# Routing weights of experts 4 to 16 spread over the partitions through DRAM and multiplied on GpSimd

## The chip, the cores and the metric

The program runs on all 8 cores of one Trainium2 chip. Each core takes 2 of the 16 images and does everything for them; the cores exchange nothing. The metric is the device time of the slowest core, in microseconds (us). A core has TensorE (PE in the profile), VectorE (DVE), ScalarE (ACT), GpSimd (POOL) and SyncE (SP, which issues most DMAs). Each engine runs its own instructions strictly in the order in which they are written, and they wait for each other by semaphores.

## What is computed

Two transformer layers on 141 rows per image (64 patches and 77 text rows) of width 256:

```
h = concat(patches @ W_tok + b, txt)
h = h + attention0(norm(h))            # rotary, softmax, output projection
h = h + experts(norm(h))
h = h + attention1(norm(h))            # q = k = v, no position
h = h + ternary_ffn(norm(h))           # weights rounded to -1, 0, 1; rows to 8 bits

experts(x):
    scores = sigmoid(x @ gate.T)       # 16 experts, 4 groups
    pick 2 groups, in them the best 4 experts by scores + bias
    w = 2.5 * scores[picked] / sum     # 0 for experts not picked
    y = sum_e w[e] * (silu(x @ G_e.T) * (x @ U_e.T)) @ D_e.T
    return y + the same with the shared expert, w = 1
```

The kernel computes all 16 experts for every row and multiplies by w, which is zero where an expert was not picked.

## The kernel before

A core's 2 x 141 = 282 rows are the columns (COLS) of almost every matmul. The change touches three places.

**The expert stage** lies between about 62 and 111 us. Branch 0 is the shared expert, branches 1 to 16 are the experts; a step handles one branch. In step e TensorE does `up_both(e)`: gate and up projections, 12 matmuls of 282 columns, since weights and inputs are split into a high and a low part (`hi_slots` and `low_r`, `x_hi` and `x_lo`) and three products are summed (L897). ScalarE makes the high part of the weights two steps ahead (`high_weights`, L1087), GpSimd the low part by a subtraction over 128x768 (`low_weights`, L497). ScalarE takes silu of the gate (L1174), VectorE multiplies it by the up projection (`branch_product`, L1489, "product" below).

The routing weight of an expert must then be multiplied in on all 128 partitions. Before the change TensorE spreads it: one matmul per expert (`weight_rows`, L908), a one-hot `select` times `w_rows`, which holds the weights as three bfloat16 parts on 48 partitions. VectorE multiplies the product by that row from PSUM (`weighted`, L1495). ScalarE rounds the result to its high part (`high_inter`, L1181), VectorE forms the low part (`low_inter`, L1500), and TensorE does `down(e)`, 6 matmuls (L917).

These stages trail the step: `behind(step, stages)` says which expert's `weighted`, `high_inter`/`low_inter` and `down` (stages 0, 1, 2) are done in a step. The lag is 4 steps for stage 0 at first and shrinks by one at each step of CATCH_UP = [8, 11, 14], where two experts are handled. In the same steps VectorE also works on the weights of the last stage: `clamped` (L1475) and `ternary` (L1482), both over 128x512, whose ScalarE part is `rounded_weights` (L1188). FIRST = 5 is the step in which TensorE transposes the routing weights (`turn_weights`, L924) and ScalarE copies them to `w_rows`.

**The start.** TensorE does 5 filler matmuls (`keep_warm`, L539), spreads the bias rows over the partitions in three parts (L848, L854 is the patch projection), does 6 more fillers, then 6 patch matmuls of 256 columns as `emb0` and `emb1` arrive. A float32 matmul stands in the trace as two instructions.

**ScalarE in the first attention** makes the high weights of branches 0 to 6 in steps 0 to 6 (`high_weights(n)` in `attention`), beside the exponentials.

The loads are all issued at the start by SyncE in a fixed order.

Of the kernel before, what the change touches and what calls it, by code (L numbers as in the profile page):

```python
# [24 lines left out]
P = 128  # L25
D = 256
# [31 lines left out]
WARM = {"start": 5, "emb": 6, "norm0": 9, "norm1": 8, "norm2": 9, "ffn0": 2, "ffn1": 4, "ffn2": 2, "ffn3": 0, "ffn4": 0}  # L58
# [20 lines left out]
FIRST = 5  # L79
# [36 lines left out]

class Chain:
# [14 lines left out]
def fusion_kernel(nc, a, out):  # L132
    ctx = ExitStack()
    with ctx:
# [14 lines left out]
        o_dram = nc.dram_tensor("o_dram", [IMAGES, SEQ * D], F32, kind="Internal").ap()  # L149

# [70 lines left out]
        select = over("select", "emb", [P, EXPERTS, P], BF16, at=4 * 4 * COLS)  # L221
        assert 4 * 4 * COLS + 2 * EXPERTS * P <= 4 * EMB_K * (P + D)
# [3 lines left out]
        w_rows = sb("w_rows", [3 * EXPERTS, COLS], BF16)  # L226
# [8 lines left out]
        w3 = route(T3 * 3 * EXPERTS // 2).bitcast(BF16).rearrange("p (t a e) -> p t a e", t=T3, a=3)  # L235
        choice, kept, chosen, weight, rest = (route(T3 * EXPERTS) for _ in range(5))
# [49 lines left out]
        l_moe = [sem(f"l_moe{g}") for g in range(MOE_LOADS)]  # L286

        s_spread, s_rows = sem("rows_spread"), sem("rows_kept")
        s_set, s_idbf, s_one, s_sel = sem("set"), sem("idbf"), sem("one"), sem("sel")
# [29 lines left out]
        s_quant, s_fchain = sem("f_quant"), sem("f_chain")  # L319
# [13 lines left out]
        def maxima_psum(n):  # L333

            return turned if n < 3 or n == UNITS - 1 else half_psum[(n + 1) // 2 % 2]

# [13 lines left out]
        with nc.Block() as block:  # L350
            @block.sync
            def _(sp):
# [11 lines left out]
                sp.dma_start(w_o0g[:, :, :], a["w_o0g"]).then_inc(l_o0g, 16)  # L364
                for g in range(MOE_LOADS):
                    es = slice(MOE_LOAD * g, min(BRANCHES, MOE_LOAD * (g + 1)))
                    sp.dma_start(moe_raw[:, es, :], a["moe"][:, es, :]).then_inc(l_moe[g], 16)
# [3 lines left out]
                sp.dma_start(w_l1[:, :, :], a["w_l1"]).then_inc(l_l1, 16)  # L371

# [33 lines left out]
            def _(pool):  # L406
# [8 lines left out]
                for part in range(3):  # L415
                    pool.wait_ge(s_sel, part + 1)
                    pool.affine_select(out=one_hot[:, :], in_=one_hot[:, :], compare_op=ALU.not_equal, fill=1.0, base=-EXPERTS * part,
                                       pattern=[[-1, EXPERTS]], channel_multiplier=1).then_inc(s_sel, 1)
                pool.wait_ge(s_sel, 4)
# [65 lines left out]
                for half in range(2):  # L485
                    es = slice(EXPERTS // 2 * half, EXPERTS // 2 * (half + 1))
                    V.tensor_tensor(select[0:3 * EXPERTS, es, :], one_hot[0:3 * EXPERTS, es].unsqueeze(2).broadcast_to([3 * EXPERTS, EXPERTS // 2, P]),
                                    ones[0:3 * EXPERTS, :].unsqueeze(1).broadcast_to([3 * EXPERTS, EXPERTS // 2, P]), ALU.mult).then_inc(s_sel, 1)
# [44 lines left out]
            def _(pe):  # L533
# [324 lines left out]
                keep_warm(2)  # L858
# [42 lines left out]
                def weight_rows(e):  # L901

                    if e == 1:
                        pe.wait_ge(s_wT, TILES)
                        pe.wait_ge(s_sel, 6)
                    if e >= 3:
                        pe.wait_ge(s_in, e - 2)
                    M.matmul(bank[4 + e % 2][:, 0:COLS], select[0:3 * EXPERTS, e - 1, :], w_rows[:, :], start=True, stop=True).then_inc(s_wb, 1)  # L908
# [11 lines left out]
                def turn_weights():  # L920
                    pe.wait_ge(s_inv, 1)
                    for i, t in enumerate(ORDER[1]):
                        pe.wait_ge(s_w, 1)
                        M.transpose(bank[5][:, :].bitcast(BF16)[0:3 * EXPERTS, P * t:P * t + ROWS[t]],  # L924
                                    w3[0:ROWS[t], t, :, :].rearrange("p a e -> p (a e)"), ident_bf[0:ROWS[t], 0:ROWS[t]]).then_inc(s_tw, 1)
# [5 lines left out]
                for e in range(BRANCHES):  # L931
# [5 lines left out]
                    for x in behind(e, 0):  # L937
                        weight_rows(x)
                    for x in behind(e, 2):
                        down(x)  # L940
                for e in range(BRANCHES, LAST_EXPERT_STEP + 1):
                    for x in behind(e, 0):
                        weight_rows(x)
# [92 lines left out]
            def _(act):  # L1036
# [8 lines left out]
                def copy_norm(n):  # L1045

                    for i, t in enumerate(ORDER[n]):
# [55 lines left out]
                def attention(layer):  # L1103
                    for n in range(LAST_STEP + 1):
# [36 lines left out]
                S.activation(ident_bf[:, :], ident, ACT.Copy).then_inc(s_idbf, 1)  # L1141
                copy_norm(0)
# [33 lines left out]
                def high_inter(e):  # L1176

                    act.wait_ge(*((s_in, e) if e else (s_prod, 1)))
# [11 lines left out]
                for e in range(BRANCHES):  # L1190
# [3 lines left out]
                    if e == FIRST:  # L1194
                        for i, t in enumerate(ORDER[1]):
                            act.wait_ge(s_tw, TILES)
                            cols = slice(TCOL[t], TCOL[t] + ROWS[t])
                            S.activation(w_rows[:, cols], bank[5][:, :].bitcast(BF16)[0:3 * EXPERTS, P * t:P * t + ROWS[t]], ACT.Copy).then_inc(s_wT, 1)
# [652 lines left out]
```

## Time and profile before

| | us |
|---|---|
| median of 3 runs | 179.38 (179.22 to 179.9) |
| the profiled execution | 180.13 |
| its span, core 6, the slowest | 178.3 |
| spans of the 8 cores | 176.6 to 178.3 |
| expert stage, steps 8 to 14 | 21.56 (from 79.78 to 101.34) |

The profile shows one execution, on its slowest core. The span goes from the core's first instruction to its last; the rest of the execution's time, 1.8 us here, lies around it. TensorE is the busiest engine by far. In a row of the timeline the first number is the start, the second the time to the end of the last instruction of the row; where instructions overlap, the distance between two starts, here called the pitch, is what one of them costs a busy engine.

### The profile page before, as it was taken

What the parts mean: (1) busy time and instruction counts of PE and PEld (TensorE: products, weight loads), DVE (VectorE), ACT (ScalarE), POOL (GpSimd) and SP (SyncE); (2) the same over time, 40 slices, a digit from 0 to 9 for tenths busy, and PEclk for the clock granted to TensorE, in tenths of its full rate; (3) what the DMA queues carried; (4) which work ended last, traced back from release to release, by engine and by line L of the source; (5) the groups of instructions that cost most, each with busy time, mean ns of one, the idle gap of its engine ahead of it and who ended that gap; (6) DMA issues with size and microseconds to landing.
All of it is one profiled execution on the core that took longest, in us unless ns stands there. A gap on an engine that the chain in (4) does not pass through costs nothing.

```text
span 178.3 us, 3941 instructions; the slowest of 8 cores (176.6 to 178.3 us)
## 1 busy us (share of the span) xinstructions
PE 160.9 (90%) x1505; PEld 126.1 (71%) x1505; DVE 112.6 (63%) x341; ACT 90.1 (51%) x190; POOL 66.7 (37%) x117
## 2 busy tenths in 40 slices
PE   7999999999977998999999998889999996777583
PEld 6498866677755898988988987867677754543362
DVE  1203567567414659679999994766857723569971
ACT  2202225377688984587869533411245452377740
POOL 7944932986500461025756600480200101421000
PEclk9999999999999999999999999999999999999858
DMA  5899999999600000000000000000001031200001
GB/s 108 226 316 325 322 349 332 328 345 327 237 0 2 0 4 0 0 4 2 0 0 0 4 0 2 0 4 0 4 2 19 16 34 34 34 0 4 0 18 47
DMA packets 7888, 15.37 MB, mean 86 GB/s; under 512 B 5020, under 2 KB 5584, under 8 KB 6718
## 3 DMA queue, kind: packets, MB, share of 16 engines
q1 hardware_dynamic: 7543, 14.82, 27.1%
q10 hardware_dynamic: 263, 0.17, 0.5%
q8 instruction: 12, 0.20, 0.5%
q0 software_dynamic: 64, 0.13, 0.3%
q14 instruction: 6, 0.05, 0.1%
HBM read 14.54 MB, written 0.58 MB: 85 GB/s over the span
## 4 chain that ended last, share of the span: by engine, by line
PE 72%; DVE 12%; ACT 7%; issue 4%; SPq 1%; DMA 1%; POOL 1%; ACTq 0%; DVEq 0%; POOLq 0%
PE psum L897 13%; PE psum L917 9%; PE psum L636 6%; PE psum L539 4%; PE psum L669 3%; PE psum L682 3%; PE psum L1005 3%; PE psum L725 3%; PE psum L848 3%; PE psum L593 3%; PE psum L839 2%; PE psum L584 2%; PE psum L604 2%; ACT magnitude L1095 2%; PE psum L908 2%
## 5 line engine op out<-in xcount | busy, mean ns | idle before, releaser
L497 POOL TENSOR_TENSOR low_r<-moe_raw,hi_slots 128x768 fp32r<-128x768 f32 x17 | 31.6, 1870 | 26.5 <-ACT hi_slots L1087 26.5
L897 PE MATMUL psum<-x_split,hi_slots 128*128 128x282 f32 x136 | 29.5, 297 | 0.6 <-DVE products_k_parts L1489 0.5
L897 PEld LDWEIGHTS psum<-x_split,hi_slots 128*128 128x128 f32 x136 | 22.5, 189 | 1.3 <-DVE products_k_parts L1489 0.7
L897 PE MATMUL psum<-x_split,low_r 128*128 128x282 f32 x68 | 19.9, 293 | 0.0
L539 PE MATMUL psum<-ones 128*128 128x128 f32 x98 | 15.8, 313 | 1.0 <-POOL round_c L410 1.0
L1345 DVE TENSOR_REDUCE psum<-psum 128x4 f32<-128x564 f32 x16 | 12.0, 752 | 6.6 <-PE psum L636 6.2
L539 PEld LDWEIGHTS psum<-ones 128*128 128x128 f32 x98 | 14.5, 222 | 2.0 <-POOL round_c L410 1.0
L917 PE MATMUL psum<-inter_split,hi_slots 128*128 128x282 f32 x68 | 15.1, 313 | 0.0
L1061 ACT ACTIVATE pT<-psum 128x564 f32<-128x564 f32 x16 | 10.3, 641 | 9.1 <-PE psum L654 9.1
L1087 ACT ACTIVATE hi_slots<-moe_raw 128x768 fp32r<-128x768 f32 x17 | 14.1, 837 | 0.0
L427 POOL TENSOR_SCALAR rstd<-mean_var 77x1 f32<-77x1 f32 (+1 forms) x12 | 2.3, 195 | 29.9 <-DVE mean_var L1297 29.3
L1475 DVE TENSOR_SCALAR ffn_raw<-ffn_raw 128x512 f32<-128x512 f32 x12 | 13.1, 1102 | 0.0
L897 PEld LDWEIGHTS psum<-x_split,low_r 128*128 128x128 f32 x68 | 12.9, 190 | 0.0
L1174 ACT ACTIVATE silu<-psum 128x282 f32<-128x282 f32 x17 | 6.8, 406 | 11.3 <-PE psum L897 9.7
L917 PEld LDWEIGHTS psum<-inter_split,hi_slots 128*128 128x128 f32 x68 | 10.6, 189 | 2.1 <-DVE inter_split L1500 0.9
L1075 ACT ACTIVATE shift_rows<-psum 64x141 bf16<-64x141 f32 x16 | 4.5, 282 | 12.3 <-PE psum L707 12.2
L917 PE MATMUL psum<-inter_split,low_r 128*128 128x282 f32 x34 | 10.0, 294 | 0.0
L1188 ACT ACTIVATE ffn_raw<-ffn_raw,round_c,w_inv 128x512 f32<-128x512 f32 x12 | 9.7, 808 | 0.4 <-DVE w_inv L1392 0.4
L1377 DVE RECIPROCAL o_den<-psum 128x8 f32<-128x8 f32 x8 | 1.7, 208 | 11.5 <-PE psum L751 11.5
L513 POOL DMA_DIRECT2D xn<-o_dram x2 | 1.3, 632 | 20.3 <-DMA o_dram<-r_out 20.3
L448 POOL TENSOR_TENSOR q_rem<-q_all,consts 128x52 f32<-128x52 f32 x16 | 4.0, 274 | 10.6 <-DVE q_all L1403 5.6
L1067 ACT ACTIVATE pT_rem<-psum 128x282 f32<-128x282 f32 x8 | 3.3, 406 | 8.3 <-PE psum L685 8.3
(224 smaller groups left out, 397.5 us busy)
## 6 DMA issues: line engine op xcount, KB each, us to landing
moe_raw<-in_moe SPq DMA_DIRECT2D x5, 1152.0 KB, 20.0
ffn_raw<-in_ffn SPq DMA_DIRECT2D x3, 1024.0 KB, 31.5
emb<-in_emb SPq DMA_DIRECT2D x2, 576.0 KB, 8.1
w_l<-in_w_l SPq DMA_DIRECT2D x1, 1024.0 KB, 36.0
moe_raw<-in_moe SPq DMA_DIRECT2D x1, 768.0 KB, 27.3
w_attn<-in_w_k SPq DMA_DIRECT2D x1, 512.0 KB, 11.1
w_attn<-in_w_q SPq DMA_DIRECT2D x1, 512.0 KB, 11.3
w_attn<-in_rope SPq DMA_DIRECT2D x1, 282.0 KB, 11.3
```

Source lines behind the costliest of these rows:

```text
L497: V.tensor_tensor(low_r[:, e, :], moe_raw[:, e, :], hi_ring[e % HI_RING].bitcast(F32), ALU.subtract).then_inc(s_wlo, 1)
L539: M.matmul(where[:, 0:P], ones[:, :], ones[:, :], start=True, stop=True)
L593: mm = M.matmul(bank[LATE_BANK[c]][:, 0:COLS], w[:, k, P * c:P * (c + 1)], xT[:, k, :], start=(k == 0), stop=(k == KT - 1))
L636: mm = M.matmul(rows_psum[:, j, SEQ * i:SEQ * (i + 1)], image_cols(q_all[mine, c0 + i, :], b, 0, P), image_cols(keys[mine, c0 + i, :], b, ...
L897: mm = M.matmul(bank[2 * half + e % 2][:, 0:COLS], w[:, cols], x[:, k, :], start=(k == 0 and i == 0), stop=(k == KT - 1 and i == 2))
L917: mm = M.matmul(bank[6 + m][:, 0:COLS], w, x[:, u, :], start=(e == 0 and i == 0), stop=(e == BRANCHES - 1 and i == 2))
L1061: S.activation(pT[:, n % 2, :, :], keys_psum, ACT.Exp).then_inc(s["exp"], 1)
L1087: S.activation(hi_ring[e % HI_RING], moe_raw[:, e, :], ACT.Copy).then_inc(s_whi, 1)
L1174: S.activation(silu[:, e % 2, :], bank[e % 2][:, 0:COLS], ACT.Silu).then_inc(s_silu, 1)
L1188: S.activation(x, x, ACT.Identity, bias=round_c[:, :], scale=w_inv[:, g:g + 1]).then_inc(s_q, 1)
L1345: V.tensor_reduce(raw, rows_psum.rearrange("p g (i k) -> p g i k", i=2), AX.X, ALU.max, negate=True).then_inc(s["mx"], 1)
L1475: V.tensor_scalar(x, x, ROUND - 1.0, ROUND + 1.0, ALU.max, ALU.min).then_inc(s_qc, 1)
```

## The change

* `turn_weights` moves to step 4 (FIRST = 4) and transposes the float32 weights; the three-way bfloat16 split of them on VectorE is gone. `w_rows` is float32 on 16 partitions.
* TensorE spreads only the weights of experts 1 to 3 (ROWS_BY_PE = 3), now by float32 matmuls.
* For experts 4 to 16 SyncE stores `w_rows` to DRAM (`w_dram`), waits for that, and reads it back in four loads (ROW_LOADS) that repeat each row on all 128 partitions (`wide`).
* GpSimd multiplies the products of experts 4 to 16 by these rows, in order between its `low_weights`; VectorE does so only for experts 1 to 3.
* At the start the third part of the bias rows is spread after the first transposes instead of before the patch matmuls, ScalarE copies it instead of VectorE, and the 6 fillers ahead of the patch matmuls become 2 behind that spread, where 2 stood before.
* The high weights of branches 0 to 6 are made one attention step later; the load of `w_o0g` goes behind two loads of expert weights.

```diff
-WARM = {"start": 5, "emb": 6, ...
+WARM = {"start": 5, "emb": 2, ...
-FIRST = 5
+FIRST = 4
+ROWS_BY_PE = 3
+ROW_LOADS = [(4, 6), (6, 9), (9, 13), (13, 17)]
...
                 sp.wait_ge(s_spread, 3)
                 sp.dma_start(w_l1[:, :, :], a["w_l1"]).then_inc(l_l1, 16)
+                sp.wait_ge(s_wT, 1)
+                sp.dma_start(w_dram, w_rows[:, :]).then_inc(st_rows, 16)
+                sp.wait_ge(st_rows, 16)
+                for g, (e0, e1) in enumerate(ROW_LOADS):
+                    sp.dma_start(wide(e0, e1), w_dram[e0 - 1:e1 - 1].unsqueeze(0).broadcast_to([P, e1 - e0, COLS])).then_inc(l_wide[g], 16)
...
-                for e in range(HI_EARLY, BRANCHES):
+                for e in range(HI_EARLY, HI_RING):
                     low_weights(e)
+                def weighted(e):
+                    pool.wait_ge(s_prod, e + 1)
+                    pool.wait_ge(l_wide[row_load(e)], 16)
+                    V.tensor_tensor(prod[e % PROD_RING], prod[e % PROD_RING], wide(e), ALU.mult).then_inc(s_inp, 1)
+                for step in range(HI_RING - AHEAD, LAST_EXPERT_STEP):
+                    if step + AHEAD < BRANCHES:
+                        low_weights(step + AHEAD)
+                    for x in behind(step, 0):
+                        if x > ROWS_BY_PE:
+                            weighted(x)
...
-                for j in range(3):
+                def spread(j):
                     M.matmul(bank[4 + j][:, 0:ROW_CUT[j + 1] - ROW_CUT[j]], ones[0:1, :], one_row[:, ROW_CUT[j]:ROW_CUT[j + 1]],
                              start=True, stop=True).then_inc(s_spread, 1)
-                keep_warm(WARM["emb"])
+                spread(0)
+                spread(1)
...
                 turn_norm(0, range(2))
-                keep_warm(2)
+                spread(2)
+                keep_warm(WARM["emb"])
...
                     for x in behind(e, 0):
-                        weight_rows(x)
+                        if x <= ROWS_BY_PE:
+                            weight_rows(x)
...
-                            if n < HI_EARLY:
-                                high_weights(n)
+                            if 1 <= n <= HI_EARLY:
+                                high_weights(n - 1)
...
                     for x in behind(e, 0):
-                        weighted(x)
+                        if x <= ROWS_BY_PE:
+                            weighted(x)
```

GpSimd in the expert stage. Before, the subtractions of branches 7 to 16 stand in one row:

```order
43 L427 TENSOR_SCALAR rstd<-mean_var 128x1
44 L429 TENSOR_TENSOR rstd<-rstd,expo 128x1
45 L497 TENSOR_TENSOR low_r<-moe_raw,hi_slots 128x768 x10
46 L427 TENSOR_SCALAR rstd<-mean_var 128x1
47 L429 TENSOR_TENSOR rstd<-rstd,expo 128x1
```

And after (`wide_first` and `wide_last` are the rows read back; `products_k_all` and `products_k_parts` hold the products):

```order
45 L521 TENSOR_TENSOR low_r<-moe_raw,hi_slots 128x768 x4
46 L534 TENSOR_TENSOR products_k_all<-products_k_all,wide_first 128x282 x2
47 L521 TENSOR_TENSOR low_r<-moe_raw,hi_slots 128x768
48 L534 TENSOR_TENSOR products_k_all<-products_k_all,wide_first 128x282
49 L521 TENSOR_TENSOR low_r<-moe_raw,hi_slots 128x768
50 L534 TENSOR_TENSOR products_k_all<-products_k_all,wide_first 128x282
```

From step 8 on each subtraction is followed by one multiplication, or by two in the steps of CATCH_UP; after the last subtraction five multiplications are left.

VectorE in the steps around 8, before:

```order
119 L1495 TENSOR_TENSOR products_k_parts<-products_k_parts,psum 128x282
120 L1475 TENSOR_SCALAR ffn_raw<-ffn_raw 128x512
121 L1500 TENSOR_TENSOR inter_split<-products_k_parts,inter_split 128x282
122 L1482 TENSOR_SCALAR ffn_q<-ffn_raw 128x512
123 L1489 TENSOR_TENSOR products_k_parts<-silu,psum 128x282
124 L1495 TENSOR_TENSOR products_k_all<-products_k_all,psum 128x282 x2
```

And after, from the last `weighted` of VectorE (expert 3) on:

```order
118 L1537 TENSOR_TENSOR products_k_parts<-products_k_parts,psum 128x282
119 L1517 TENSOR_SCALAR ffn_raw<-ffn_raw 128x512
120 L1542 TENSOR_TENSOR inter_split<-products_k_parts,inter_split 128x282
121 L1524 TENSOR_SCALAR ffn_q<-ffn_raw 128x512
122 L1531 TENSOR_TENSOR products_k_parts<-silu,psum 128x282
123 L1517 TENSOR_SCALAR ffn_raw<-ffn_raw 128x512
```

The multiplication with an operand in PSUM is gone from a step; clamp, low part and ternary stay in their places.

TensorE at the start, before:

```order
2 L848 MATMUL psum<-w_l,ones 128x512 x2
3 L848 MATMUL psum<-w_l,ones 128x272
4 L539 MATMUL psum<-ones 128x128 x6
5 L854 MATMUL psum<-emb 128x256 x6
6 L550 MATMUL psum<-consts,xn 128x77 x4
7 L539 MATMUL psum<-ones 128x128 x2
```

And after:

```order
2 L885 MATMUL psum<-w_l,ones 128x512 x2
3 L892 MATMUL psum<-emb 128x256 x6
4 L586 MATMUL psum<-consts,xn 128x77 x4
5 L885 MATMUL psum<-w_l,ones 128x272
6 L575 MATMUL psum<-ones 128x128 x2
```

The patch matmuls now come straight after two spreads; the third spread stands between the transposes and the key projections.

## Rows read from the trace of the kernel before

**Rows 1.** The page: its head, and TensorE's line of its first part.
```profile
span 178.3 us, 3941 instructions; the slowest of 8 cores (176.6 to 178.3 us)
...
PE 160.9 (90%) x1505; PEld 126.1 (71%) x1505; DVE 112.6 (63%) x341; ACT 90.1 (51%) x190; POOL 66.7 (37%) x117
```
**Rows 2.** The chain that ended last, in order of time: start, us, what.
```profile
20.51 0.95 PE psum L584 x4
...
98.60 1.56 PE psum L897 x12
100.17 0.34 PE psum L908 x2
...
110.90 0.46 DVE oT L1573
```
**Rows 3.** Busy time by stretch, core 6; instructions in brackets.
```profile
core 6: us, PE busy (x) PEld busy (x) DVE busy (x) ACT busy (x) POOL busy (x), PEclk, DMA share, GB/s
...
79.78:101.34 21.56, 21.52 (x151) 19.01 (x150) 21.23 (x40) 15.98 (x32) 13.63 (x8) 1.00 0.01 1
```
**Rows 4.** Timeline of TensorE, steps 6 and 7: start, us, line, operation, count.
```profile
76.33 0.29 PE L897 MATMUL psum<-x_split,hi_slots 128*128 128x282 f32 x1
76.55 0.41 PE L908 MATMUL psum<-w_rows,select 48*128 48x282 bf16 x2
76.89 0.40 PE L897 MATMUL psum<-x_split,hi_slots 128*128 128x282 f32 x1
...
78.43 0.29 PE L897 MATMUL psum<-x_split,hi_slots 128*128 128x282 f32 x1
78.66 0.29 PE L908 MATMUL psum<-w_rows,select 48*128 48x282 bf16 x1
78.88 0.53 PE L917 MATMUL psum<-inter_split,hi_slots 128*128 128x282 f32 x2
```
**Rows 5.** Timeline of GpSimd; what ended an idle time stands in brackets.
```profile
16.57 2.09 POOL L436 TENSOR_TENSOR h<-h,rows_bc 77x256 f32<-77x256 f32 x3 [0.59 <-DVE xn L1305]
...
64.05 3.63 POOL L497 TENSOR_TENSOR low_r<-moe_raw,hi_slots 128x768 fp32r<-128x768 f32 x2 [3.61 <-ACT hi_slots L1087]
79.20 1.85 POOL L497 TENSOR_TENSOR low_r<-moe_raw,hi_slots 128x768 fp32r<-128x768 f32 x1 [11.51 <-ACT hi_slots L1087]
81.97 1.85 POOL L497 TENSOR_TENSOR low_r<-moe_raw,hi_slots 128x768 fp32r<-128x768 f32 x1 [0.93 <-ACT hi_slots L1087]
...
87.66 2.13 POOL L497 TENSOR_TENSOR low_r<-moe_raw,hi_slots 128x768 fp32r<-128x768 f32 x1 [0.92 <-ACT hi_slots L1087]
```
**Rows 6.** Timeline of VectorE, steps 0 and 8.
```profile
66.88 0.84 DVE L1527 TENSOR_TENSOR route<-consts,route 128x24 f32<-128x24 f32 x1
...
67.97 0.21 DVE L1530 TENSOR_TENSOR route<-route,route 128x48 f32<-128x48 f32 x1
...
79.56 1.77 DVE L1475 TENSOR_SCALAR ffn_raw<-ffn_raw 128x512 f32<-128x512 f32 x1
81.25 0.44 DVE L1500 TENSOR_TENSOR inter_split<-products_k_parts,inter_split 128x282 fp32r<-128x282 f32 x1
81.61 0.41 DVE L1482 TENSOR_SCALAR ffn_q<-ffn_raw 128x512 bf16<-128x512 f32 x1
81.95 0.43 DVE L1489 TENSOR_TENSOR products_k_parts<-silu,psum 128x282 f32<-128x282 f32 x1
```
**Rows 7.** Timelines of VectorE and GpSimd behind the expert stage.
```profile
116.94 1.09 DVE L1482 TENSOR_SCALAR ffn_q<-ffn_raw 128x512 bf16<-128x512 f32 x3
...
116.43 2.18 POOL L436 TENSOR_TENSOR h<-h,rows_bc 77x256 f32<-77x256 f32 x1 [0.52 <-DVE xn L1305]
```
**Rows 8.** Timeline of TensorE at the start, and when the patches' two loads landed.
```profile
3.44 4.68 PE L848 MATMUL psum<-w_l,ones 1*128 1x512 f32 x6
8.06 2.93 PE L539 MATMUL psum<-ones 128*128 128x128 f32 x12
10.78 3.06 PE L854 MATMUL psum<-emb 128*128 128x256 f32 x12
...
DMA to landing us min/median/max: 6.9/8.1/9.4
```
**Rows 9.** Timeline of ScalarE at the end of the first attention.
```profile
47.82 0.41 ACT L1081 ACTIVATE o_raw<-psum 128x282 f32<-128x282 f32 x1 [0.24 <-PE psum L736]
48.25 0.28 ACT L1075 ACTIVATE shift_rows<-psum 64x141 bf16<-64x141 f32 x1
```
**Rows 10.** The page's DMA part: queue 1, and a read of a small DRAM tensor.
```profile
q1 hardware_dynamic: 7543, 14.82, 27.1%
...
xn<-o_dram POOLq DMA_DIRECT2D x2, 64.0 KB, 2.2
```

More of the change, by code:

```diff
@@ L114, in behind, with row_load @@
     return range(1 if step == FIRST + 1 else max(1, last(step - 1) + 1), last(step) + 1)
+def row_load(e):
+    return next(g for g, (e0, e1) in enumerate(ROW_LOADS) if e0 <= e < e1)
 class Chain:
@@ L225, in fusion_kernel @@
         yT = oT
-        w_rows = sb("w_rows", [3 * EXPERTS, COLS], BF16)
+        w_rows = over("w_rows", "o_raw", [EXPERTS, COLS])
         at = [0]
@@ L234, in fusion_kernel @@
         scores = route(T3 * EXPERTS)
-        w3 = route(T3 * 3 * EXPERTS // 2).bitcast(BF16).rearrange("p (t a e) -> p t a e", t=T3, a=3)
-        choice, kept, chosen, weight, rest = (route(T3 * EXPERTS) for _ in range(5))
+        choice, kept, chosen, weight = (route(T3 * EXPERTS) for _ in range(4))
         pairs = route(T3 * EGROUPS * 6).rearrange("p (g x) -> p g x", x=6)
@@ L286, in fusion_kernel @@
         l_moe = [sem(f"l_moe{g}") for g in range(MOE_LOADS)]
+        st_rows = sem("st_rows")
+        l_wide = [sem(f"l_wide{g}") for g in range(len(ROW_LOADS))]
         s_spread, s_rows = sem("rows_spread"), sem("rows_kept")
-        s_set, s_idbf, s_one, s_sel = sem("set"), sem("idbf"), sem("one"), sem("sel")
+        s_set, s_sel = sem("set"), sem("sel")
         s_mm_emb, s_emb = sem("mm_emb"), sem("emb_added")
@@ L414, in _ @@
                 pool.memset(one_hot[:, :], 0.0).then_inc(s_sel, 1)
[L415 to L419, printed above, removed]
+                pool.wait_ge(s_sel, 1)
+                pool.affine_select(out=one_hot[:, :], in_=one_hot[:, :], compare_op=ALU.not_equal, fill=1.0, base=0,
+                                   pattern=[[-1, EXPERTS]], channel_multiplier=1).then_inc(s_sel, 1)
+                pool.wait_ge(s_sel, 2)
                 def powers(n, tiles=range(TILES)):
@@ L484, in _ @@
                 pool.wait_ge(s_mm_emb, 1)
[L485 to L488, printed above, removed]
+                V.tensor_tensor(select[0:EXPERTS, :, :], one_hot[0:EXPERTS, 0:ROWS_BY_PE].unsqueeze(2).broadcast_to([EXPERTS, ROWS_BY_PE, P]),
+                                ones[0:EXPERTS, :].unsqueeze(1).broadcast_to([EXPERTS, ROWS_BY_PE, P]), ALU.mult).then_inc(s_sel, 1)
                 pool.wait_ge(s_set, 4)
@@ L921, in turn_weights @@
                     pe.wait_ge(s_inv, 1)
[L922 to L925, printed above, removed]
+                    pe.wait_ge(s_w, 1)
+                    for t in range(TILES):
+                        mm = M.transpose(bank[5][0:EXPERTS, TCOL[t]:TCOL[t] + ROWS[t]], weight[0:ROWS[t], EXPERTS * t:EXPERTS * (t + 1)],
+                                         ident[0:ROWS[t], 0:ROWS[t]])
+                    mm.then_inc(s_tw, 1)
                 def up_both(e):
@@ L1043, in keep_rows, with copy_norm @@
                     S.activation(h[0:ROWS[t], t, :], new_rows(i), ACT.Copy).then_inc(s_h[3], 1)
-                def copy_norm(n):
-                    for i, t in enumerate(ORDER[n]):
+                def copy_norm(n, tiles=range(TILES)):
+                    for i in tiles:
+                        t = ORDER[n][i]
                         r = ROWS[t]
@@ L1194, in _ @@
                     if e == FIRST:
[L1195 to L1198, printed above, removed]
+                        act.wait_ge(s_tw, 1)
+                        S.activation(w_rows[:, :], bank[5][0:EXPERTS, 0:COLS], ACT.Copy).then_inc(s_wT, 1)
                     if HI_RING <= e + AHEAD < BRANCHES:
```

51 lines of the change are left out of this document (29 added, 22 removed).

## The prediction

> **What bounds the kernel now.** I read the page first: TensorE is busy 90% of a span of 178.3 us, VectorE 63%, GpSimd 37% [rows 1]. The chain of waits in order of time runs through the expert stage almost only on TensorE, and the weight rows (L908) are links of it [rows 2]. So every L908 taken away seems to pay. The averages hide a second thing, which the busy time by stretch shows: in steps 8 to 14, 21.56 us, TensorE is busy 21.52 and VectorE 21.23, GpSimd 13.63 [rows 3]. VectorE's own timeline says why. The clamp L1475 over 128x512 lasts 1.77 us in step 8, while three L1482 of that size run in 1.09, a pitch of 0.34 [rows 6, 7]. It ends at 81.33; GpSimd's subtraction, from 79.20, ended at 81.05 [rows 5]. VectorE stood behind GpSimd. The other way round, GpSimd's bias addition of 0.70 us lasts 2.18 when five such VectorE instructions run back to back, and the subtraction at 87.66 lasts 2.13 instead of 1.85 behind one [rows 5, 7]. Something that these instructions need is held by one of the two engines at a time; I call it the gate. Products, which read a PSUM operand, run beside the subtraction (81.95 against one that starts at 81.97).
>
> Does `low_inter`, which reads two SBUF operands, go through the gate too? It never meets a subtraction in the trace. But L1527, a small one with two SBUF operands, lasts 0.84 us under a subtraction where L1530 of twice the size takes 0.21, and ends at 67.72, just behind GpSimd's 67.68 [rows 5, 6]. I take it as yes. The Trainium skill, SBUF — State Buffer, section "Who interferes with whom", states the same: VectorE in its two-port modes, or with two SBUF inputs against a GpSimd instruction that reads SBUF, and GpSimd exclude each other for a whole instruction. That rule speaks against moving work to GpSimd here; what follows needs only the rows.
>
> **The change part by part.**
>
> *TensorE is relieved.* A single L908 costs the distance 78.43 to 78.88, 0.45, less the usual 0.13 (12 matmuls in 1.56 us): 0.32. Two together cost 76.33 to 76.89, 0.56 - 0.13 = 0.43 [rows 2, 4]. Experts 4 to 16 are 3 pairs and 7 singles: 3 x 0.43 + 7 x 0.32 = 3.5 us off the path, if TensorE stays the bound.
>
> *What is left there gets dearer.* Experts 1 to 3 cost 0.43 + 0.32 = 0.75 before. A float32 matmul of 282 columns is two instructions, and four take 0.95 us [rows 2], so 0.48, plus up to 0.2 for the change of kind: 0.6, three of them 1.8. With some 0.1 for float32 transposes, TensorE reaches step 8 about 1.15 us later (0.7 to 1.4). VectorE loses four small instructions of the split, ahead of `turn_weights`, which is why that can move a step forward without a new wait; I cost it at nothing, cover being the projections of step 4; without cover it would cost a few tenths.
>
> *GpSimd's new work.* The trace has no 128x282 multiplication on GpSimd. Two bounds: 256 columns take 2.09 / 3 = 0.70, 768 take 3.63 / 2 = 1.8 [rows 5]. By the slope between them (2.15 ns per column) 282 columns cost 0.755. The first bound is near, so 0.70 to 0.8.
>
> *The gate's account for steps 8 to 14.* Before: 7 subtractions x 1.8 = 12.6, 7 clamps and 7 ternaries x 0.34 = 4.8, 9 low parts x 0.36 (81.25 to 81.61, rows 6) = 3.2; 20.6 of 21.56 us. It is 96% taken already. VectorE's `weighted` stood outside it, as it read PSUM. After: 10 multiplications x 0.755 = 7.55 more: 28.2 us. TensorE's work there would be about 20 us (7 steps of 18 matmuls and 2 more `down` of 6, at 0.13, make 18, and the changes between kinds the rest). So the gate becomes the bound, and the 3.5 us saved on TensorE turn into waiting.
>
> When does the stage end? The gate is loaded from the subtraction of step 8 on: 81.97 before, plus 1.15 = 83.1. Then 28.2 us: 111.3. Left behind are 3 multiplications and 5 low parts, 3 x 0.755 + 5 x 0.36 = 4.1: 115.4. The last `down`, 0.79, and the handovers among engines, 0.3: 116.4, against 110.9 before [rows 2]. **+5.5 us.** In the drain ScalarE's roundings stand between multiplication and low part; they are covered by the next expert's multiplication.
>
> *DRAM.* `w_rows` is ready near 74; a store and a read take about 2.2 us each [rows 10], so the first rows are there near 79.5 with transfer, and are first used behind the subtraction that starts at 83.1. All four loads are 1664 rows of 1128 bytes; queue 1 took 27.1% x 178.3 x 16 / 7543 = 0.10 us of an engine per packet [rows 10], over 16 engines 10.6 us: the last is there by 90, and used past 98. Hidden, with 5 us and more in hand. Behind SyncE's waits stand only the output stores of the second attention, 60 us later.
>
> *The start.* Patch matmuls start at 10.78, behind fillers. Their data landed at about 8.1 and 11.0 (6.9 and 9.4 after issues at 1.2 and 1.6) [rows 8]. Without fillers the first half runs from 8.1, the second from 11.0. Twelve fillers' instructions of 128 columns take 2.93 us, 0.24 each, and 12 patch instructions of 256 columns then take 0.25 each: TensorE went from the lower of its two levels, 1.2 GHz, to 2.4 GHz as the patch matmuls began, with the granted clock shown as 1.00 in both. At 2.4 GHz the patches end at 12.5, 1.4 us earlier; at 1.2 GHz at 13.6, 0.3 earlier. Against that stand the third spread, 0.5 to 1.0 us (4.68 us for six instructions, the last two half as long), and its copy, now ahead of the key projections, less 0.3 us of slack that TensorE had there. Net -1.0 to +0.6; I take -0.3. Other cores have their landings earlier or later by 1 us; the slowest decides.
>
> *ScalarE in the first attention.* In step 7 a high weight of 0.73 us now stands between `o_raw`, done at 48.12, and `shift_rows`, which began at 48.25 [rows 9] and on which TensorE waits next: 0 to 0.7, I take +0.5. The one taken from step 0 had nothing behind it.
>
> *Sum.* -0.3 + 0.5 + 5.5 = +5.7 us on the profiled execution's 180.13, that is 185.8. The median of the runs is 0.75 under that execution: **185.1 us**.
>
> **The rivals.**
>
> *Worse turns at the gate (B).* My 28.2 us let no idle time into the gate. VectorE's instructions kept GpSimd out for 1.5 us by following each other closely [rows 7]. If a subtraction and its multiplication do the same to VectorE, or if the engines alternate one by one, VectorE gets to its product late and the gate stands idle during it, 0.36, and often during one more handover: 0.4 to 0.7 us a step over 7 steps, 2.8 to 4.9 more: 187.9 to 190, say 189. For it: in a step VectorE has three gated instructions, GpSimd two or three. Against: one waiting engine may well be let in at each end of an instruction.
>
> *Low parts are free (C).* If `low_inter` does not use the gate, the account is 28.2 - 3.2 = 25.0, ending at 108.1; the last multiplications take 2.3, rounding, low part and `down` 1.7: 112.1, +1.2. 180.13 + 1.2 + 0.2 - 0.75 = 180.6. Against it stands L1527.
>
> *The change does what it is built for (D).* If GpSimd's small multiplications slip between VectorE's instructions, in what is now waiting within the clamps, TensorE stays the bound: -3.5, +1.15, and the wait for L908 in the drain goes, some 0.3: -2.7 with the start and attention +0.2, so 176.9. For it: GpSimd is idle for 8 us of the 21.56 [rows 3]. Against: VectorE's clamps and low parts fill just that idle time. It decides itself by whether the gate's load per step, 28.2 / 7 = 4.0 us against 3.1 us a step before, can be met.
>
> *Late rows.* If the read-back took 5 us longer than its rows say, GpSimd would wait in step 8 and every `low_weights` behind it too; small, and it would only add to A or B.
>
> **How the numbers follow.** A, the forecast, 0.47 (183.5 to 186.7); B 0.24; C 0.11; D 0.18. The range leaves out D and the far end of B: **179.5 to 190.5**. This kernel's runs can tell about 0.5% from no change, 0.9 us. Faster is D, 0.18; same is the lower half of C, 0.05; slower is the rest, 0.77.
>
> **What would show it.** In the profile after: GpSimd's and VectorE's gated instructions stand end to end through steps 8 to 14, at 3.6 us for an ordinary step; TensorE, busy 21.52 of 21.56 before, waits for the low part (L1542) or VectorE's product about 1 us a step; `low_inter`, 0.44 us in the trace now, is stretched to 1 us and more. A multiplication starts long after its rows landed. If instead `low_inter` keeps its 0.44 us, C holds. If TensorE stays busy through the stage and a step takes 2.5 to 2.6 us, D holds and the account of the gate is wrong. The forecast fails too if the clock level falls in TensorE's new waits (then more than B), or if the start shifts all by over 1 us.

## The result, and the profile after

| us | before | after |
|---|---|---|
| median | 179.64 (179.22 to 180.04, 4 runs) | 183.58 (182.53 to 186.11, 4 runs) |
| ratio | | 1.0198 (1.0157 to 1.0238) |
| middle one of the 8 core spans, median of the runs | 177.0 | 179.9 |
| slowest core, median of the runs | 177.9 | 181.8 |
| stage, first product to end | 44.4 | 48.0 |
| of it, first product to product of branch 7 | 12.3 | 13.4 |
| of it, product of branch 7 to end | 32.07 | 34.6 |

The change makes the kernel 2% slower. The two rows on core spans before are from all 60 runs of it in this study. Ratios leave out executions in which single cores or a die were disturbed, medians do not; the profiled execution after (186.11) had such cores, so its page shows core 4 and I read core 3 (span 180.0). "Product" is L1489 before and L1531 after, "end" the first copy to `oT` on VectorE; both stages are the same on all eight cores to 0.1 us, so these marks are the ruler for all that follows. "Gate" is the prediction's word for what VectorE's instructions with SBUF operands and GpSimd's exclude each other by.

The head of the page after and TensorE's line answer to [rows 1]:

```profile
span 184.3 us, 3891 instructions; the slowest of 8 cores (180.0 to 184.3 us)
...
PE 161.1 (87%) x1483; PEld 125.5 (68%) x1483; DVE 116.7 (63%) x323; ACT 90.7 (49%) x189; POOL 75.3 (41%) x127
```

Busy time from the product of branch 7 to that of branch 14, core 3 after and core 6 before:

```profile
core 3: us, PE busy (x) PEld busy (x) DVE busy (x) ACT busy (x) POOL busy (x), PEclk, DMA share, GB/s
80.11:104.95 24.84, 20.56 (x141) 18.61 (x141) 24.03 (x31) 16.30 (x32) 21.08 (x15) 1.00 0.17 66
```
```profile
78.83:100.26 21.43, 21.39 (x149) 19.01 (x148) 21.10 (x39) 15.85 (x31) 13.51 (x7) 1.00 0.01 2
```

TensorE was busy 21.39 of 21.43 us and is now 20.56 of 24.84. It waits, and GpSimd is busy 21.08 us instead of 13.51. The page's share of TensorE, 87 against 90%, shows next to nothing of it. The waits of core 3 between 81.7 and the end say for whom (last: total, times, longest):

```profile
ACT silu L1217 <- PE psum L936: 8.7, 8, 1.8
PEld psum L956 <- DVE inter_split L1542: 6.7, 7, 1.5
PE psum L956 <- DVE inter_split L1542: 4.9, 6, 1.2
ACT inter_split L1227 <- POOL products_k_all L534: 2.4, 4, 0.8
```

4.9 us of waiting for low parts, and only 2.4 us for the multiplications themselves. The low parts are not late because they have much to do. GpSimd's timeline, which answers to [rows 5], and VectorE's:

```profile
83.69 2.11 POOL L521 TENSOR_TENSOR low_r<-moe_raw,hi_slots 128x768 fp32r<-128x768 f32 x1 [1.38 <-ACT hi_slots L1127]
85.76 1.94 POOL L534 TENSOR_TENSOR products_k_all<-products_k_all,wide_first 128x282 f32<-128x282 f32 x2
87.66 2.01 POOL L521 TENSOR_TENSOR low_r<-moe_raw,hi_slots 128x768 fp32r<-128x768 f32 x1
89.63 1.00 POOL L534 TENSOR_TENSOR products_k_all<-products_k_all,wide_first 128x282 f32<-128x282 f32 x1
90.58 2.05 POOL L521 TENSOR_TENSOR low_r<-moe_raw,hi_slots 128x768 fp32r<-128x768 f32 x1
92.59 0.98 POOL L534 TENSOR_TENSOR products_k_all<-products_k_all,wide_first 128x282 f32<-128x282 f32 x1
94.08 1.84 POOL L521 TENSOR_TENSOR low_r<-moe_raw,hi_slots 128x768 fp32r<-128x768 f32 x1 [0.50 <-ACT hi_slots L1127]
...
105.08 1.85 POOL L521 TENSOR_TENSOR low_r<-moe_raw,hi_slots 128x768 fp32r<-128x768 f32 x1 [1.03 <-ACT hi_slots L1127]
106.89 3.41 POOL L534 TENSOR_TENSOR products_k_all<-products_k_all,wide_last 128x282 f32<-128x282 f32 x4
```
```profile
87.33 0.65 DVE L1517 TENSOR_SCALAR ffn_raw<-ffn_raw 128x512 f32<-128x512 f32 x1
87.90 3.03 DVE L1542 TENSOR_TENSOR inter_split<-products_k_all,inter_split 128x282 fp32r<-128x282 f32 x2
90.86 2.06 DVE L1524 TENSOR_SCALAR ffn_q<-ffn_raw 128x512 bf16<-128x512 f32 x1
92.84 0.43 DVE L1531 TENSOR_TENSOR products_k_parts<-silu,psum 128x282 f32<-128x282 f32 x1
```

Two low parts of 0.36 us each take 3.03: they wait out the subtraction that started at 87.66 and the multiplication at 89.63, and are done at 90.93, just behind the end of the latter. The ternary behind them stands under the next subtraction. The product, which reads PSUM, keeps its 0.43. A step is now closed in by GpSimd's instructions, one after the other.

### The profile page after: what moved, and what is told of

It reads as the page before. It is cut to its first block, busy times and chain, and to the rows that moved or that the text cites. A ratio compares the mean times of both kernels' runs of the same rounds, so it can differ in the third digit from the quotient of the medians.

```text
span 184.3 us, 3891 instructions; the slowest of 8 cores (180.0 to 184.3 us)
## 1 busy us (share of the span) xinstructions
PE 161.1 (87%) x1483; PEld 125.5 (68%) x1483; DVE 116.7 (63%) x323; ACT 90.7 (49%) x189; POOL 75.3 (41%) x127
## 4 chain that ended last, share of the span: by engine, by line
PE 63%; DVE 15%; ACT 9%; DMA 6%; issue 4%; SPq 1%; ACTq 0%; DVEq 0%
PE psum L936 10%; PE psum L956 7%; PE psum L672 5%; DMA emb<-in_emb 5%; DVE inter_split L1542 3%; PE psum L761 3%; PE psum L705 3%; PE psum L1044 3%; PE psum L875 3%; PE psum L718 3%; PE psum L629 3%; PE psum L620 2%; PE psum L640 2%; ACT magnitude L1135 2%; PE psum L892 2%
## 5 line engine op out<-in xcount | busy, mean ns | idle before, releaser
L521 POOL TENSOR_TENSOR low_r<-moe_raw,hi_slots 128x768 fp32r<-128x768 f32 x17 | 32.2, 1896 | 25.7 <-ACT hi_slots L1127 25.7
L575 PE MATMUL psum<-ones 128*128 128x128 f32 x86 | 13.1, 299 | 1.0 <-POOL round_c L437 1.0
L1217 ACT ACTIVATE silu<-psum 128x282 f32<-128x282 f32 x17 | 6.8, 404 | 13.7 <-PE psum L936 12.1
L575 PEld LDWEIGHTS psum<-ones 128*128 128x128 f32 x86 | 12.1, 211 | 1.8 <-POOL round_c L437 1.0
L1524 DVE TENSOR_SCALAR ffn_q<-ffn_raw 128x512 bf16<-128x512 f32 x12 | 12.5, 1054 | 0.0
L1421 DVE RECIPROCAL o_den<-psum 128x8 f32<-128x8 f32 x8 | 1.7, 207 | 12.3 <-PE psum L787 12.3
L1349 DVE TENSOR_SCALAR xn<-h,mean_var,rstd 77x256 f32<-77x256 f32 (+1 forms) x12 | 6.5, 538 | 3.6 <-POOL rstd L455 3.5
L1517 DVE TENSOR_SCALAR ffn_raw<-ffn_raw 128x512 f32<-128x512 f32 x12 | 8.5, 711 | 0.0
```

Of the source, the lines that this page charges most:

```text
L521: V.tensor_tensor(low_r[:, e, :], moe_raw[:, e, :], hi_ring[e % HI_RING].bitcast(F32), ALU.subtract).then_inc(s_wlo, 1)
L575: M.matmul(where[:, 0:P], ones[:, :], ones[:, :], start=True, stop=True)
L1217: S.activation(silu[:, e % 2, :], bank[e % 2][:, 0:COLS], ACT.Silu).then_inc(s_silu, 1)
L1517: V.tensor_scalar(x, x, ROUND - 1.0, ROUND + 1.0, ALU.max, ALU.min).then_inc(s_qc, 1)
L1524: V.tensor_scalar(ffn_q[:, g, cols], ffn_raw[:, g, cols], ROUND, None, ALU.subtract)
```

## The experiments

**Are GpSimd's multiplications the cause?** `after_small_mult` keeps all instructions and waits and cuts their size.

```diff
-V.tensor_tensor(prod[e % PROD_RING], prod[e % PROD_RING], wide(e), ALU.mult)
+V.tensor_tensor(prod[e % PROD_RING][:, 0:8], prod[e % PROD_RING][:, 0:8], wide(e)[:, 0:8], ALU.mult)
```

> The changed kernel with GpSimd's multiplications cut to 8 of 282 columns; all waits and the read-back stay, and the other columns of experts 4 to 16 go without their weights. Gate theory: some 0.7 us of each of 13 multiplications leaves GpSimd's chain. TensorE is the bound again; from the product of branch 7 to the end of the stage 34.6 us become 28.5 to 29.5 (32.07 before, less 3.5 for the rows), and the time 183.6 becomes 177.5 to 179. Rival (VectorE's clamps, ternaries and low parts against the subtractions are load enough, the multiplications only ride along): 32 or more, 181 us or more. Rival (read-back or start): 34.6 stays.

Product 7 to end: 31.07 us on all cores instead of 34.6; ratio to before 0.997 (0.993 to 1.002), median of all 10 runs 181.1. So they are the cause of the longer stage from this mark on, and read-back and start are not. But 31.07 is not the 28.5 to 29.5 that I expected of a stage bound by TensorE, and 181.1 not the 177.5 to 179. The clamp, with nothing but a subtraction against it, still lasts 1.87 us:

```profile
86.72 1.87 DVE L1517 TENSOR_SCALAR ffn_raw<-ffn_raw 128x512 f32<-128x512 f32 x1
88.51 0.81 DVE L1542 TENSOR_TENSOR inter_split<-products_k_all,inter_split 128x282 fp32r<-128x282 f32 x2
```

TensorE waits 2.2 us in all for the low parts behind such clamps. Of the relief of 3.5 us only 1.0 appears here (32.07 to 31.07).

**Is it the gate, or GpSimd's own length?** Take VectorE's gated work out, in both kernels.

```diff
-EARLY_PIECES = 10
+EARLY_PIECES = 1
```

> The changed kernel with the clamps and ternaries of steps 7 to 15 moved behind the expert stage. Gate theory: VectorE puts 14 instructions of about 0.34 us less into the gate in steps 8 to 14, so the distance from step 8 to the end of the stage falls from 33.0 to between 28.5 and 31; what the pieces cost behind the stage is read from the kernel before with the same edit, and against that one it is slower by at most 1.5 us instead of 3.9. Rival (GpSimd's chain alone is the bound, its subtractions and multiplications, whatever VectorE does): the stage keeps its 33.0 within 0.5 us.

> The kernel before with the same edit. Gate theory: there TensorE is the bound in the stage, so the distance from step 8 to the end stays near 31.1 us (at most 0.7 less) and the time rises by what the pieces cost later, 0 to 4 us over 179.6. Rival (the gate already binds before the change): the stage shortens by more than 1 us.

Product 7 to end: after 34.6 to 31.2, before 32.07 to 31.90. An edit of VectorE alone gives 3.4 us in the one kernel and 0.17 in the other; GpSimd's instructions are the same in both forms of after. So it is not GpSimd's own length that costs, but what it does together with VectorE's instructions. Both are slower as a whole (188.64 and 187.49; 1.050 and 1.044 of before), since the pieces then stand before the last stage; against each other 1.15 us instead of 3.9, as expected.

**Does the low part hold the gate (case C)?** It is formed from a PSUM bank.

```diff
-tt(inter_lo[:, e % INTER_RING, :], prod[e % PROD_RING], inter_hi...
+tt(inter_lo[:, e % INTER_RING, :], prod[e % PROD_RING] if e <= ROWS_BY_PE else bank[4][:, 0:COLS], inter_hi...
```

> The changed kernel in which the low part of experts 4 to 16 is formed from a PSUM bank instead of the product in SBUF, so that their low part is not the right one. If the low part holds the gate (as the forecast had it): its stretched instances of 1.4 to 3 us go back to 0.44, and the stage, 34.6 us, becomes shorter by 1 to 3 us. If low parts are outside the gate (case C of the prediction): nothing changes, within 0.3 us.

```profile
87.47 0.66 DVE L1517 TENSOR_SCALAR ffn_raw<-ffn_raw 128x512 f32<-128x512 f32 x1
88.05 0.80 DVE L1542 TENSOR_TENSOR inter_split<-psum,inter_split 128x282 fp32r<-128x282 f32 x2
```

The pair that took 3.03 us takes 0.80 under the same subtraction (87.81 to 89.80). 34.6 becomes 30.7, the largest gain of the three, and more than the 1 to 3 us expected; the waits of TensorE's weight loads for low parts fall from 6.7 to 1.8 us. The number of instructions on both engines is unchanged, so this shows the gate itself: of all that stands at it the low part is what TensorE waits for. Case C is refuted. The Trainium skill, SBUF — State Buffer, section "Who interferes with whom", says that VectorE with at most one SBUF input, outside its two-port modes, does not contend with GpSimd; the trace agrees, with 0.80 instead of 3.03. The whole is 0.999 (0.993 to 1.005) of before.

**VectorE as the multiplier.**

```diff
-pool: V.tensor_tensor(prod[...], prod[...], wide(e), ALU.mult)
+dve:  tt(prod[x % PROD_RING], prod[x % PROD_RING], wide(x), ALU.mult).then_inc(s_inp, 1)
```

> The changed kernel with the multiplications of experts 4 to 16 on VectorE, from the same rows in SBUF. Gate theory: a multiplication holds the gate for about 0.36 us instead of 0.85, 10 in steps 8 to 14 save about 5 us of gate time, so the stage becomes shorter by 2 to 4.5 us: 179 to 181.5 us in all, and GpSimd's subtractions go back to about 1.85 to 2.1 us. Rival (VectorE is full too, and its own order is the bound): VectorE gets later with its products and the time stays at 183.6 or rises.

My theory fell here, and the rival held (VectorE gets later): 189.91 us (187.18 to 191.14), product 7 to end 37.0 to 40.7, by core. Each multiplication is cheap when free (0.36), but one subtraction now stops a longer row on VectorE, in which the low part comes behind multiplications and clamp, and here meets the next subtraction as well:

```profile
84.67 2.46 DVE L1606 TENSOR_TENSOR products_k_all<-products_k_all,wide_first 128x282 f32<-128x282 f32 x2
87.39 2.05 DVE L1541 TENSOR_TENSOR inter_split<-products_k_parts,inter_split 128x282 fp32r<-128x282 f32 x1
```

Then TensorE waits up to 3 us at once, and something new comes up. Core 5 by stretch, with the columns of [rows 3] (the granted clock is third from the end):

```profile
80.00:85.00 5.00, 5.00 (x35) 4.43 (x34) 4.47 (x10) 3.71 (x7) 2.17 (x2) 1.00 0.84 267
85.00:90.00 5.00, 2.12 (x15) 1.90 (x14) 5.00 (x6) 3.13 (x7) 3.86 (x2) 0.86 0.21 88
90.00:95.00 5.00, 5.00 (x23) 5.00 (x22) 2.71 (x8) 2.17 (x4) 1.07 (x1) 0.50 0.01 3
95.00:100.00 5.00, 5.00 (x39) 5.00 (x37) 4.11 (x7) 2.68 (x6) 2.39 (x2) 0.95 0.00 0
```

After a wait of 2.88 us TensorE ran at 0.50, its lower level of 1.2 GHz: 23 matmuls in 5 us instead of 35. One wait at the gate costs a second time.

**Was TensorE's relief worth nothing?** Add GpSimd's load and leave TensorE's rows.

```diff
                 for e in range(HI_EARLY, BRANCHES):
                     low_weights(e)
+                    if e - AHEAD >= CATCH_UP[0]:
+                        for _ in range(2 if e - AHEAD in CATCH_UP[:2] else 1):
+                            V.tensor_tensor(spare.pop(0), rows_bc[:, 0:COLS], rows_bc[:, COLS:2 * COLS], ALU.mult)
```

> The kernel before with nine 128x282 multiplications of GpSimd from SBUF into a spare tile, behind the subtractions of steps 8 to 14 (two in steps 8 and 11); nobody waits for them, and TensorE keeps its L908. Gate theory: the stage, 32.07 us from the product of branch 7 to its end, is bound by the same gate load as in the changed kernel and becomes 33.5 to 34.8, so the relief of TensorE was worth next to nothing; time 181.2 to 182.5. Rival (GpSimd's multiplications add up whole on the path): 32.1 plus 9 times 0.85, near 39.7. Rival (they find room in GpSimd's idle time): 32.1 stays.

A miss: 37.4 us (38.4 on two cores, whose clock is 0.99), 186.56 in all, ratio 1.036 (1.030 to 1.042). Nine multiplications that nobody waits for cost 5.4 us, 0.60 each; ten, of which somebody waits, cost 2.5 where TensorE is relieved. The difference, 2.9 us, is what the change takes off elsewhere: 3.5 us of L908 from TensorE, but also ten `weighted` of 0.36 us, 3.6 us, from VectorE, which here still stand between product and clamp. The two were not tried apart, so how much of the 2.9 is TensorE's is not shown. The relief was in any case not worth nothing. I read it so that TensorE, ScalarE's high weights (GpSimd waits for them: 2.60 us at 93.85 in this kernel), the subtraction and the low part make one loop, in which an addition anywhere counts in part.

**The start alone, attention alone.** The diffs are those parts of the change.

> The kernel before with only the part of the change at the start. Prediction: minus 0.3 us (minus 1.0 to plus 0.6), so the first product of the expert stage comes at 66.6 instead of 66.9 on the mean of the cores, and 179.3 us in all. Rival (the start gives away what it gains, as the third spread and its copy come before the key projections): no change, within 0.2 us. Rival (patch matmuls at the lower clock level): slower by up to 0.6.

> The kernel before with only the high weights one step later and the load of w_o0g two loads later. Prediction: plus 0.5 us (0 to 0.7), as the high weights of branch 6 stand between o_raw and shift_rows. Rival (earlier steps gain what the last one loses, or TensorE has slack there): within 0.2 us of no change.

Attention: 1.007 (1.004 to 1.009), the middle core at 177.6 instead of 177.0. From the start of `o_raw` (47.42) to the next exponential (49.26) core 3 after takes 1.84 us; before it was 1.21 (48.07 to 49.28):

```profile
47.42 0.41 ACT L1121 ACTIVATE o_raw<-psum 128x282 f32<-128x282 f32 x1 [0.24 <-PE psum L772]
47.72 0.84 ACT L1127 ACTIVATE hi_slots<-moe_raw 128x768 fp32r<-128x768 f32 x1
48.58 0.28 ACT L1115 ACTIVATE shift_rows<-psum 64x141 bf16<-64x141 f32 x1
49.26 0.64 ACT L1101 ACTIVATE pT<-psum 128x564 f32<-128x564 f32 x1 [0.39 <-PE psum L690]
```

The start is two-faced. The ratio is 0.991 (0.988 to 0.994) and the middle core 175.3, 1.7 us less. But all 12 runs have a median of 179.66, the same as before: in 7 of 12 the slowest core is more than 2.2 us behind the middle one, in 4 of 60 before. Cores 1 and 6 of the profiled execution, TensorE:

```profile
3.45 3.78 PE L849 MATMUL psum<-w_l,ones 1*128 1x512 f32 x4
7.16 5.08 PE L856 MATMUL psum<-emb 128*128 128x256 f32 x12
12.07 0.43 PE L550 MATMUL psum<-consts,xn 77*128 77x77 f32 x4
12.43 0.72 PE L849 MATMUL psum<-w_l,ones 1*128 1x272 f32 x2
```
```profile
7.15 2.93 PE L856 MATMUL psum<-emb 128*128 128x256 f32 x6
11.09 2.93 PE L856 MATMUL psum<-emb 128*128 128x256 f32 x6 [1.01 <-DMA emb<-in_emb]
13.81 0.72 PE L550 MATMUL psum<-consts,xn 77*128 77x77 f32 x4
14.46 1.27 PE L849 MATMUL psum<-w_l,ones 1*128 1x272 f32 x2
```

On core 6 the second load of patches lands late, TensorE stands for 1.01 us, and it works at half pace until 18.7: four 77-column transposes take 0.72 instead of 0.43, the spread 1.27 instead of 0.72. Its first product comes at 69.39, core 1's at 65.40. In the kernel before six fillers stand in this place [rows 8]; whether they had covered just this is tried last.

**A version that takes the good parts.** Experts 14 to 16 are multiplied after GpSimd's last subtraction has started, mostly with the gate free. They get rows from DRAM, TensorE keeps the others, VectorE multiplies all.

```diff
+                for t in range(TILES):
+                    sp.dma_start(w_dram[TCOL[t]:TCOL[t] + ROWS[t], :], weight[0:ROWS[t], EXPERTS * t + LATE_FROM - 1:EXPERTS * (t + 1)])
...
+                    if e >= LATE_FROM:
+                        tt(prod[e % PROD_RING], prod[e % PROD_RING], wide[:, :, e - LATE_FROM], ALU.mult).then_inc(s_in, 1)
```

> The kernel before in which only experts 14 to 16 get their rows through DRAM, stored straight from the routing weights, and VectorE multiplies by them from SBUF. GpSimd's last subtraction lies in step 14, so these three multiplications find the gate free. Gate theory: TensorE loses three single L908 of 0.32 us and their handovers, minus 0.7 to minus 1.2 us in the stage, 178.5 to 179.0 in all. Rival (rows in DRAM are costly wherever they are multiplied, or the drain waits for VectorE): no gain or a loss.

> The kernel before with the start part of the change and with the rows of experts 14 to 16 through DRAM, now in rows of 3 values for each of the 282 columns, so that the store is 282 small packets instead of 846 of 4 bytes. If the loss of before_late3 came from its store of single values: no step of the stage over 3.4 us, the stage shorter by 0.7 to 1.2 us than before, and 177.0 to 177.4 us in all (the start part alone gave 0.991 of the time before). If the loss came from VectorE's reads in SBUF: the steps of 5 us stay.

> The same for experts 12 to 16. Experts 12 and 13 are multiplied in step 14, in which GpSimd still has its last subtraction: TensorE saves 0.43 us more, the gate takes two more instructions. Gate theory: between 0.3 us faster and 0.5 us slower than with experts 14 to 16. Rival (only TensorE's work counts): 0.4 us faster.

`before_late3`, whose store is one value of 4 bytes per packet: 181.82 us, 1.011 (1.007 to 1.015), a miss. Between store and read-back SyncE waits 11 to 17 us, by core (on core 4 from 75.2 to 86.3). There the products of branches 10 and 11 come 5.8 and 5.0 us behind the one before them, where 3.3 and 3.0 were; ScalarE stands idle for 3.9 us ahead of the silu of branch 10, then TensorE waits 2.0 us and its granted clock falls to 0.72. With three values per packet (`start_late3_b`) the same wait is 3 to 6 us, no step is over 3.3 us, and product 7 to end is 31.06 on all eight cores, 1.0 less than before, as expected. So the loss came with the store of single values and not with VectorE's reads; how the small packets make the silu late I did not find out, so this cause is not shown beyond the two runs. As a whole: 179.03 us of 6 runs, 0.993 (0.988 to 0.998), middle core 174.8; 177.0 to 177.4 had been expected, without the late cores. With experts 12 to 16 it is 181.57, 1.012 (1.007 to 1.017), outside what either theory gave: the stage takes 32.1 us on some cores and 34.0 on others of one execution. Their orders at the gate differ:

```profile
99.10 2.99 POOL L509 TENSOR_TENSOR low_r<-moe_raw,hi_slots 128x768 fp32r<-128x768 f32 x1 [1.54 <-ACT hi_slots L1105]
```
```profile
100.32 2.05 DVE L1494 TENSOR_SCALAR ffn_raw<-ffn_raw 128x512 f32<-128x512 f32 x1
102.29 0.44 DVE L1523 TENSOR_TENSOR inter_split<-products_k_parts,inter_split 128x282 fp32r<-128x282 f32 x1
```

Here (core 2) the subtraction got in between VectorE's multiplications and its clamp; TensorE waited and ran at 0.50 from 104 to 106. On core 4 the same subtraction, started at 99.04, came behind VectorE's clamp, low part and ternary, lasted 4.05 us, and the stage took 32.1.

Last, fillers between the two halves of the patch matmuls:

```diff
                 for k in range(EMB_K):
+                    if k == EMB_K // 2:
+                        keep_warm(2)
```

> start_late3_b with two fillers (four instructions of 128 columns, 0.24 us each at the lower clock level) between the two halves of the patch matmuls. Theory: with the start part, a core whose second patch load lands late lets TensorE wait about 1 us and then keeps the lower clock level for some 7 us more; that core comes 3 us later than the others and sets the time in about half of the executions. The fillers cover that wait: no core's first product of the expert stage comes after 68 us (69.4 to 70.4 on single cores in the traces without them), the slowest core stays within 1.5 us of the median core in nearly every run, the median core is 0.3 to 1.0 us slower than without fillers, and all runs have a median of 177.8 to 178.6 us. Rival (the late cores are late for another reason): single cores still come 3 us late, and the runs still spread over 4 us.

178.96 us of 12 runs against 179.76, 0.9935 (0.9901 to 0.9969): faster than before, by half a per cent, and 2.5% faster than after. As a cure for late cores it failed in the main, and 177.8 to 178.6 was missed. Core 5, whose second half is covered, is at full pace at 12.5; but core 1 waited 1.91 us for the *first* load, ahead of which these fillers do not stand:

```profile
9.13 2.93 PE L870 MATMUL psum<-emb 128*128 128x256 f32 x6 [1.91 <-DMA emb<-in_emb]
11.85 1.06 PE L551 MATMUL psum<-ones 128*128 128x128 f32 x4
12.70 2.25 PE L870 MATMUL psum<-emb 128*128 128x256 f32 x6
```

Its first product comes at 68.08 and not at 69.4 or later, as the second half runs up to full pace. Core 5 is later still, at 68.32, for another reason, as the rival had it: its granted clock fell at the end of the first attention.

```profile
50.00:60.00 10.00, 7.95 (x62) 6.05 (x63) 3.19 (x14) 6.96 (x16) 0.32 (x2) 0.87 0.00 1
```

So 6 of 12 runs still have a core more than 2.2 us behind the middle one, from at least two causes. The fillers cost the middle core nothing, 174.7 against 174.8, where 0.3 to 1.0 had been expected.

## Why the prediction held, and where it did not

**What held.** Direction, mechanism and range: a time of 183.6 against 185.1. The gate takes over in steps 8 to 14, VectorE's low part is stretched past 1 us, TensorE waits for it (4.9 us in six waits; I had said about 1 us a step), the first rows landed at about 81.3 (issued at 75.5, 5.8 to landing), and are used at 85.8. The sign of 3.6 us a step holds only on the mean (24.84 / 7); single steps lie between 1.5 and 5.9. C and the case of late rows are refuted (C's own sum comes to 180.8, not the 180.6 that it gives). D needed GpSimd's multiplications to slip in between VectorE's instructions; here VectorE's slip in between GpSimd's. B did not come: GpSimd stood idle 2.2 us, and the chain was shorter than the account, not longer.

That the total missed by only 1.5 us is in part luck. The stage grew by 3.6 us, not by 5.5; 1.0 us of late cores, for which the sum had no term, filled part of the gap. On the middle core the change costs 2.9 us, half of the 5.7 of the sum.

**The gate's account was mis-sized; it is the term that failed.** Predicted were 28.2 us from 83.1, and 4.35 us for the stage from step 8 on. Measured is a chain on GpSimd from 83.69 to 108.6, 24.9 us, and 2.1 for the stage from step 8 on (2.5 from the product of branch 7). GpSimd's prices were about right: a subtraction 1.81 (94.08 to 95.89), a multiplication 0.83 to 0.85 where I had 0.755: 7 x 1.81 + 10 x 0.83 = 21.0. The error is in VectorE's share. I charged each of its instructions in full, 4.8 + 3.2 = 8.0 us. In the trace the 7 subtractions take 13.7 and the 10 multiplications 9.0 from start to start (idle time left out), 22.7, so VectorE's instructions between them lengthen the chain by only 1.7; the other 2.2 us are waits for ScalarE. By full lengths 21.0 + 8.0 = 29.0 us of instructions passed in 24.9. So charging both engines the whole time is wrong: a GpSimd instruction here grows by up to 0.26 us when VectorE comes in ahead of it (2.07 against 1.81), and by 0.1 on the mean of the 17, not by 0.36. Two engines that exclude each other for a whole instruction, as the prediction has it, would not fit 29.0 into 24.9 either. An engine may need the gate for a part of its instruction only (a GpSimd multiplication of 8 columns still takes 0.34 to 0.41 us), but no run here shows that by itself. The account was 3.3 us too long, and the drain hid part of this: from 108.6 to the end are 6.1 us, where the sum had 5.1.

**"The 3.5 us saved on TensorE turn into waiting" is wrong as it stands.** By `before_pool_load`, TensorE's 3.5 and VectorE's 3.6 us of relief together were worth 2.9; the share of each is open. The two misses have one root: I took the largest load for the time, where waits among four engines add up.

**Before step 8** I said +1.15 (0.7 to 1.4). By the product of branch 7 it is +1.05, but by then only two of the three float32 rows are done; the third stands at 79.93, behind that step's last projection. TensorE starts step 8 at 81.49, 14.74 us behind the first product, where it was 79.78, 13.26 behind: +1.48, outside the range. A float32 row costs 0.88 us, not 0.6: the steps with one are 2.44 us apart, 12 matmuls at 0.13 are 1.56.

```profile
75.06 0.74 PE L947 MATMUL psum<-w_rows,select 16*128 16x282 f32 x2
...
77.50 0.74 PE L947 MATMUL psum<-w_rows,select 16*128 16x282 f32 x2
...
79.93 0.74 PE L947 MATMUL psum<-w_rows,select 16*128 16x282 f32 x2
...
81.49 0.29 PE L936 MATMUL psum<-x_split,hi_slots 128*128 128x282 f32 x1
```

From four instructions in 0.95 I had taken half for two and a margin of up to 0.2 for the change of kind; the margin was too small. The rows alone are +1.7 (two at 0.88 against 0.54 for the pair before, and the third 0.45 dearer than the single one), where I had 1.05; the transposes became some 0.15 cheaper, where I had 0.1 dearer. The split that VectorE lost was rightly costed at nothing: the last of the products that stood behind it comes 0.65 us earlier (6.64 us behind the first product, before 7.29), but TensorE did not wait for it, and the next product comes at 8.49 against 8.20.

**Attention**: +0.5 predicted, +0.6 on the middle core and +0.63 in the rows. (`o_raw` ends at 48.23 by its row, not at 48.12; nothing in the sum hangs on it.) **Start**: -0.3 predicted (-1.0 to +0.6), -1.7 on the middle core and nothing on the median of the slowest. I had written that the slowest decides and then summed a mean; the price of a late landing with the clock was the missing rival. In after the slowest core is 1.9 us behind the middle one, 0.9 before, so the 3.9 us of the result are 2.9 of the middle core and 1.0 of this spread. The parts on the middle core, 3.6 + 0.6 - 1.7 = 2.5, leave 0.4 open. Part of the 1.7 is not explained either: first products came only 0.6 earlier (median of the cores), the rest lies behind the stage, where 5 of 8 cores kept a clock of 1.00 from 160 to 174 us against 2 of 8 before.

## What to carry to other kernels

Before work goes to GpSimd, look at what VectorE has in SBUF at that time, and which of these instructions the busiest engine waits for. Moving that one operand to PSUM was worth 3.9 us here, more than taking away GpSimd's multiplications (3.5); but it was tried with a bank that does not hold the product, and what it costs to have the product there is not shown. Count what an instruction adds to the other engine's chain from start to start, not its length. And where fillers stand ahead of a load, read the landing times of all cores before they are taken away: the gain shows on the middle core, the loss on the slowest.

## What was not expected of the hardware

* A wait of TensorE of 1 to 3 us can cost as much again: after 2.88 us the granted clock was 0.50 for the next 5 us. At the start, where TensorE still runs at the lower pace, a core that waited 1.01 us kept it until 18.7, while one that did not wait was at full pace by 12.1; the granted clock shows 1.00 for both.
* VectorE's multiplication of 282 columns lasts 0.45 us from a contiguous row, 0.53 where `wide` has a value every 12 bytes, 0.68 where every 20, two of them in 1.36.
* A GpSimd multiplication of 8 columns still takes 0.34 to 0.41 us, one of 282 takes 0.83.
